# Two attention layers on 8 cores: the steps that only turn a ring of PSUM banks on become two two-column products

### What does this kernel compute?

```
# layer 0 (layer 1: the same with its own weights, a box mask instead of sem and of spatial_mask)
q = x @ Wq;  k = text @ Wk;  v = text @ Wv;  k_ip = ip @ Wk_ip;  v_ip = ip @ Wv_ip
text_out = softmax(q_h @ k_h.T * scale) @ v_h                       # per head
sem      = (softmax(q @ k.T * scale) @ text) @ ip.T * scale         # over all channels
ip_out   = softmax(q_h @ k_ip_h.T * scale + 0.5 * sem) @ v_ip_h * spatial_mask
x        = (text_out + ip_out) @ Wout + bout + x
```

### What was edited?

Each fill step issues two products of the identity with its first two columns, the first signalling that the bank is full and the second that it is free. Before, it issued 1 + N full products of 128 by 128 with N = 2, 10, 1, 1, 1 and 7, in order of time. N no longer has a meaning and is written as 1 everywhere. The order of steps and the banks they get stay as they are.

```diff
-2.oT.0.2 ... 3.kt.0 2.out.0 2.fill.2.304 2.qs.1.1 2.xT.1 2.q.1 3.k.0.0 3.k.0.1 3.k.0.2 3.qs.0.2
+2.oT.0.2 ... 3.kt.0 2.out.0 2.fill.1.304 2.qs.1.1 2.xT.1 2.q.1 3.k.0.0 3.k.0.1 3.k.0.2 3.qs.0.2
...
-3.exp.0.0.2 2.fill.10.90 3.mT.0.1 3.exp.0.1.0 3.exp.0.1.1 3.exp.0.1.2 3.pv.0.0 ...
+3.exp.0.0.2 2.fill.1.90 3.mT.0.1 3.exp.0.1.0 3.exp.0.1.1 3.exp.0.1.2 3.pv.0.0 ...
 3.exp.0.3.0 ... 3.kip 2.fill.1.303 3.pv.0.4
 3.oT.0.0 2.exp.1.0.0 3.oT.0.1 2.exp.1.0.1 3.ks.1.1 3.oT.0.2 3.begin.v.1.0 2.fill.1.305 2.exp.1.0.2 3.qs.1.0 3.hsT.0 3.qs.1.2 2.exp.1.1.0 3.out.0
 2.fill.1.313 3.xT.1 2.exp.1.1.1 3.q.1 ...
...
-2.fill.7.324
+2.fill.1.324
@@
                 elif kind == "fill":
                     t = claim(b, *step)
-                    nc.tensor.matmul(t[:, 0:P], identf, identf, start=True, stop=True).then_inc(full(b, *step), 1)
-                    for n in range(step[1]):
-                        last = nc.tensor.matmul(t[:, 0:P], identf, identf, start=True, stop=True)
-                    last.then_inc(free(b, *step), 1)
+                    nc.tensor.matmul(t[:, 0:2], identf, identf[:, 0:2], start=True, stop=True).then_inc(full(b, *step), 1)
+                    nc.tensor.matmul(t[:, 0:2], identf, identf[:, 0:2], start=True, stop=True).then_inc(free(b, *step), 1)
```

More of the change, by code:

```diff
@@ L79 @@
 2.exp.0.4.0 3.qs.0.3 2.exp.0.4.1 2.ks.1.3 2.exp.0.4.2 1.out.1 2.pv.0.2 2.pv.0.3 2.pv.0.4 2.oT.0.0 1.store.1 2.oT.0.1 2.kip 2.v.1.2 2.residual.0
-2.oT.0.2 3.ctx.0.0 3.ctx.0.1 3.qs.0.0 3.q.0 2.hsT.0 3.ctx.0.2 3.kt.0 2.out.0 2.fill.2.304 2.qs.1.1 2.xT.1 2.q.1 3.k.0.0 3.k.0.1 3.k.0.2 3.qs.0.2
+2.oT.0.2 3.ctx.0.0 3.ctx.0.1 3.qs.0.0 3.q.0 2.hsT.0 3.ctx.0.2 3.kt.0 2.out.0 2.fill.1.304 2.qs.1.1 2.xT.1 2.q.1 3.k.0.0 3.k.0.1 3.k.0.2 3.qs.0.2
 2.max.1.0 2.qs.1.0 2.qs.1.3 2.qs.1.2 2.max.1.8 3.gram.0 3.qs.0.1 2.max.1.2 2.max.1.10 3.tp.0 2.max.1.4 3.tpn.0 2.max.1.6 3.v.0.0 2.max.1.16 2.max.1.18
@@ L84 @@
 3.max.0.16 3.max.0.17 3.mT.0.0 3.begin.v.0.3 3.v.0.2 3.max.0.18 3.max.0.19 3.max.0.12 3.v.0.3 3.exp.0.0.0 3.max.0.13 3.max.0.14 3.max.0.15 3.exp.0.0.1
-3.exp.0.0.2 2.fill.10.90 3.mT.0.1 3.exp.0.1.0 3.exp.0.1.1 3.exp.0.1.2 3.pv.0.0 3.exp.0.2.0 3.exp.0.2.1 3.masked 3.exp.0.2.2 3.ks.1.3 3.ks.0.2 3.pv.0.1
+3.exp.0.0.2 2.fill.1.90 3.mT.0.1 3.exp.0.1.0 3.exp.0.1.1 3.exp.0.1.2 3.pv.0.0 3.exp.0.2.0 3.exp.0.2.1 3.masked 3.exp.0.2.2 3.ks.1.3 3.ks.0.2 3.pv.0.1
 3.exp.0.3.0 3.exp.0.3.1 3.exp.0.3.2 3.pv.0.2 3.extra 3.exp.0.4.0 3.ks.1.0 3.exp.0.4.1 3.exp.0.4.2 3.residual.0 3.pv.0.3 3.kip 2.fill.1.303 3.pv.0.4
```

### What does the profiler show before the change?

One profiled execution on the slowest core, in us unless ns is written; L12 is line 12 of the kernel. 1 busy time (PEld: TensorE's weight loads), 2 busy tenths in 40 slices (PEclk: granted clock), 3 DMA queues, 4 the chain that ended last, 5 costly groups with the idle time before them and its releaser, 6 DMA issues.

```text
span 287.4 us, 7259 instructions; the slowest of 8 cores (283.9 to 287.4 us)
## 1 busy us (share of the span) xinstructions
PE 277.2 (96%) x2850; PEld 243.4 (85%) x2850; DVE 185.2 (64%) x572; ACT 134.6 (47%) x306; POOL 54.6 (19%) x105
## 2 busy tenths in 40 slices
PE   7999999999999989899999999999999999899997
PEld 4798997669999879799999889898888988787875
DVE  3659598660558888644397879562598886019733
ACT  2365326753321866834322777652121376355650
POOL 1804910000283000000490000002470001040000
DMA  6987656476564325214572015514680003651001
GB/s 156 294 304 178 152 60 232 141 253 142 127 163 117 97 82 110 61 43 115 128 163 64 21 24 128 174 39 116 152 196 9 2 3 66 141 130 33 5 5 40
DMA packets 21764, 32.10 MB, mean 112 GB/s; under 512 B 5564, under 2 KB 17306, under 8 KB 21723
## 3 DMA queue, kind: packets, MB, share of 16 engines
q1 hardware_dynamic: 17154, 22.66, 29.2%
q0 software_dynamic: 3552, 7.83, 12.3%
q10 hardware_dynamic: 1024, 1.15, 1.4%
HBM read 11.93 MB, written 0.57 MB: 44 GB/s over the span
## 4 chain that ended last, share of the span: by engine, by line
PE 88%; ACT 5%; DVE 3%; DMA 2%; issue 1%; SPq 1%; DVEq 0%; ACTq 0%
PE ring_banks L1005 46%; PE outputs_pair L1156 10%; PE ring_banks L1133 9%; PE ring_banks L1117 9%; PE ring_banks L1015 6%; PE ring_banks L1201 4%; ACT prob L602 3%; DVE row_max L791 2%; PE ring_banks L1264 2%; PE outputs_pair L1117 2%; DMA q_st<-max_rows 2%; DVE prob L808 1%; ACT rowT L548 1%; SPq L400 1%; PE ring_banks L1246 1%
## 5 line engine op out<-in xcount | busy, mean ns | idle before, releaser
L1133 PE MATMUL ring_banks<-q_st,k_st 103*125 103x224 f32 x240 | 41.4, 287 | 1.3 <-DMA q_st<-max_rows 1.3
L1005 PE MATMUL ring_banks<-w_hi,ctx_hi 128*125 128x320 f32 (+1 forms) x128 | 41.6, 325 | 0.7 <-ACT val L573 0.4
L808 DVE TENSOR_TENSOR prob<-ring_banks,semT 125x448 f32<-125x448 f32 x60 | 34.5, 618 | 8.6 <-PE ring_banks L1133 8.3
L1005 PE MATMUL ring_banks<-w_lo,ctx_hi 128*125 128x320 f32 (+1 forms) x128 | 39.6, 309 | 0.0
L1005 PE MATMUL ring_banks<-w_hi,ctx_lo 128*125 128x320 f32 (+1 forms) x128 | 39.6, 309 | 0.0
L1117 PE MATMUL ring_banks<-k_st,q_st 96*112 96x376 f32 (+1 forms) x130 | 37.4, 356 | 1.4 <-issue 1.3
L1133 PEld LDWEIGHTS ring_banks<-q_st,k_st 103*125 103x125 f32 x240 | 33.8, 188 | 5.7 <-issue 2.7
L602 ACT ACTIVATE prob<-prob 125x448 f32<-125x448 f32 x60 | 32.7, 577 | 12.0 <-DVE prob L808 11.7
L1156 PE MATMUL outputs_pair<-prob,val 125*17 125x112 f32 x1280 | 37.2, 260 | 0.9 <-ACT prob L602 0.5
L796 DVE CUSTOM_DVE_ANT_0 ring_banks<-ring_banks,sem_f 112x298 f32<-112x298 f32 x80 | 37.2, 466 | 0.0
L1156 PEld LDWEIGHTS outputs_pair<-prob,val 125*17 125x17 f32 x1280 | 28.6, 97 | 6.9 <-ACT prob L602 2.8
(11 more groups left out here) (141 smaller groups left out, 472.1 us busy)
## 6 DMA issues: line engine op xcount, KB each, us to landing
ctx_in<-in_ctxT_dram SPq DMA_DIRECT2D x4, 752.0 KB, 5.8
k_st<-k_hi POOLq DMA_DIRECT2D x16, 141.0 KB, 2.9
k_st<-k_hi SPq DMA_DIRECT2D x16, 141.0 KB, 2.6
q_st<-q_hi SPq DMA_DIRECT2D x24, 84.0 KB, 2.3
k_st<-k_hi POOLq DMA_DIRECT2D x16, 94.0 KB, 2.1
k_st<-k_hi SPq DMA_DIRECT2D x16, 94.0 KB, 2.5
q_st<-q_hi SPq DMA_DIRECT2D x24, 56.0 KB, 2.1
wq<-in_Wq_dram SPq DMA_DIRECT2D x2, 576.0 KB, 8.9
```

The lines of the kernel that those rows point to most:

```text
L808: nc.vector.tensor_tensor(prob[0:CT, n % 3, c * GROUP_W:(c + 1) * GROUP_W].rearrange("p (h s) -> p h s", h=4), bank(b, "exp", 0, g, c)[0:C ...
L1005: last = nc.tensor.matmul(dst, *terms[t], start=(t == 0), stop=(t == n - 1))
L1133: last = nc.tensor.matmul(t[0:CT, r * PAIR_W:r * PAIR_W + PAIR_W], k_st[place][0:K_EXP, p, c * CT:c * CT + CT], q_st[place][0:K_EXP, p, :] ...
```

### How fast was the old version?

| | us |
|---|---|
| median of 3 runs | 288.08 (287.7 to 289.01) |
| the profiled execution, its own time | 289.23 |
| its span, slowest core (7) | 287.4 |
| spans of the 8 cores | 283.9 to 287.4 |
| TensorE (PE) busy | 277.2 (96%) |
| TensorE weight loads (PEld) busy | 243.4 (85%) |
| VectorE (DVE) busy | 185.2 (64%) |
| ScalarE (ACT) busy | 134.6 (47%) |
| GpSimd (POOL) busy | 54.6 (19%) |
| chain of work that ended last | PE 88%, ACT 5%, DVE 3%, DMA 2% |
| granted TensorE clock, all cores | 1.000 |

### What happened to the run time?

Change in run time: +0.98%.

The changed kernel took 291.27 us, the median of six executions (290.39 to 296.65), beside 288.03 us for the kernel before. The ratio is 1.0098, with a 95% interval of 1.0075 to 1.012: about 1% slower. The ratios and the counts of spans leave out executions that took over 1.5% more than the fastest of their kernel, or in which a whole die ran longer at a lower clock (of the changed kernel the one of 296.65 us, which the median above includes).

A forecast was written before the change was run, and what follows sets the result against it. TensorE, busy for 96% of the span, was taken to bound the kernel. Credits of 0.6 + 0.2 + 0.2 = 1.0 us off 288.08 gave 287.1 us, range 285.8 to 288.9.

The forecast's parts named there:

- the long step hides about 1.2 us: Eleven identity products from 229.1 us; the transpose behind waits for row maxima until 230.50, so about 1.2 us is waited anyway.
- 0.6 us there: Gain credited at the long step, where scores behind the transpose can come earlier; not the 2.2 us TensorE is relieved of.
- up to 0.2 us at a short step: Repeated product at 243.87 us, 0.24 us on the chain of waits; credited 0.1 to 0.2 us.
- a pair of two-column products: In the short steps: claimed to cost at least nothing and at most what two full products cost.
- The first step: Two repeated products at 194.26 us, 0.45 us on the chain of waits; credited 0.1 to 0.2 us.
- the last step: 1.56 us, until 286.25, beside the store issued at 285.03 that ends the span; credited nothing.
- the judgement on the clock: TensorE idling some 1 us at 229.5 us could drop to 1.2 GHz, costing 3 us, for 291 us; slower 0.12.
- later waits: Waits after the credited places, none named, that may take back some of the 1.0 us gain; no size given.

### Why was the prediction wrong?

The main cause of the measured 1.0% is TensorE's clock. With the long fill step cut from eleven full products to two narrow ones, TensorE idles 0.95 us at about 228 us, and on about half of the cores its granted clock then drops from 2.4 to 1.2 GHz. On the slowest core it stays there from about 229 to 239 us, where groups of 16 products (32 records) take 1.63 us instead of 0.89. Spans at full clock average 286.0 us, as before the change; those with the clock lost average 287.1 to 289.8 us by how much they lost, and 21 of 40 had lost it. Since the time is that of the slowest of eight cores, every execution pays. Cutting the long step alone gave a ratio of 1.011 (1.0065 to 1.0155); putting it back alone gave 0.9985 (0.9944 to 1.0025) with the clock lost on 1 of 64. The idling itself is one way to lose the clock and not the only one: with eleven two-column products in the long step TensorE didn't idle, and the clock was lost on 51 of 72 spans. What held it was work of full products, or wider, in this place.

Point by point:

- The prediction said that the long step hides about 1.2 us of waiting for the last row maximum. That was right: the transpose now waits, with TensorE idle for 0.92 to 0.96 us on all eight cores.
- It credited 0.6 us there and, further on, up to 0.2 us at a short step. Of the cores that kept their clock, one won 0.4 us (35.66 us instead of 36.08 from the long step to the next row-maxima transpose) and two won nothing (36.07 and 36.25 us), as TensorE then waited for a transfer of the stacked keys. With six full products in the long step the eight cores needed 35.63 to 36.09 us, beside 36.00 to 36.12 in the kernel before. Right mechanism, half the size at best.
- It held that a pair of two-column products costs something between nothing and two full products. It costs nearly as much: eleven narrow products took 2.37 us where eleven full ones took 2.46. So the steps that had two products could give next to nothing. The first step, which went from three products to two, was credited 0.1 to 0.2 us and gave 0.01: from its first product to the transpose behind it TensorE took 0.82 us before and 0.81 after, as that transpose now waits 0.32 us for VectorE (core 7 in both).
- It said that the last step is beside the store and worth nothing. Right: the span ends 2.4 us behind the issue of the store in both kernels.
- **The step that failed** is the judgement on the clock. The prediction named the fall behind 1 us of idle time and priced it well, 3 us and 291 us, but took the clock of 1.00 in every stretch so far as a sign that it would hold, and gave a slower kernel a chance of 0.12. The clock of 1.00 was read from a kernel in which the long step stood in just this gap; with the step gone the clock fell on 21 of 40 spans, and spans with a mean clock of 0.988 and 0.982 were 2.4 and 3.8 us longer than those at full clock, on both sides of the 3 us. The Trainium skill, "TensorE: Matmul & The Clock Gate", section "What's actually happening", puts it that "the default state is throttled, and activity releases the throttle". By that, work that computes nothing used can still be what holds the clock; the runs agree, with 15 of 24 spans that lost the clock when the long step alone was cut, and 0 of 48 in the kernel before beside them.
- It said that later waits may take back some of the gain, and named none. One did: in the profiled execution TensorE waits 0.79 to 1.32 us for the transfer of the row maxima at 266 to 271 us, on cores with and without the fall, and the stretch from the transpose to the end grew from 22.3 to 23.3 to 23.8 us. It is not needed for the loss: with the long step cut alone it was absent, and the ratio was 1.011 all the same.

That earliness or later collisions would be the cause is ruled out by the run with six full products in the long step: the transpose came as early as in the changed kernel, 1.43 us behind the step's first product, the idle stretch was gone, the clock was 1.000 on all eight cores of the profiled execution, and over two executions the spans averaged 285.8 us, as before the change. (In two more executions core 3 alone lost clock, with spans of 292.6 and 292.4 us and no trace; the other cores were not longer there either, 286.0 us on average.) That the number of instructions would be it is ruled out by three products of 512 columns, which last 2.6 us: they are only 4 instructions more than the changed kernel has at that step, with the clock lost on 2 of 72, ratio 1.0024 (0.9987 to 1.006).

What stays open is why the row maxima come late in the changed kernel. In its trace a 16 KB piece of instructions moves at that moment (on core 2 from 265.62 to 266.66 us), and one of the 12 pieces of the second transfer lands at 266.72, 0.67 us behind the other eleven. On each of the eight cores the last piece lands 0.03 to 0.13 us behind the end of such a fetch. The Trainium skill, "Runtime: NRT & Kernel Launch", section "Instruction fetch mechanics", says that instructions are refilled in 16 KiB blocks over DMA, at a cost "mostly hidden". The blocks agree with the trace; whether this one held the row is only argued, since in the run with three wide products, which has the same fetch just as close (266.04 to 267.17 us on core 2), all twelve pieces landed together, at 266.36 to 266.47. It was not settled further.

### What carries over to other kernels?

Before dummy or filler work on TensorE is removed, ask what TensorE does in its place: if it idles where the filler stood, the clock of the following microseconds is at stake, and a clock of 1.00 in the trace before says nothing for it, being read with the filler in. Cut filler to the length at which the next real product is ready and no further: here six full products instead of eleven let the next step start as early as it could and lost the clock on 2 of 32 spans, not on 25 of 48. Filler of narrow products was no substitute (eleven of them: 51 of 72). No run shows that the shorter filler made the kernel faster. With eight cores the slowest sets the time, so a clock that is lost on half of the cores is about as dear as one lost on all.

### What did the hardware show that was not expected?

- An idle stretch of 0.95 us was followed by half the clock on 21 of 40 spans, and on the rest by nothing. In the profiled execution an idle stretch of 0.79 to 1.32 us at 266 to 271 us was followed by no fall on any core. So the length of the stretch alone doesn't decide; the runs don't tell what does.
- Two-column products fill TensorE's time in the profile (2.37 us for eleven, PE busy 4.00 of 4.00 us) and still let the clock fall, on 51 of 72 spans, mostly for a shorter time than the idle stretch did. Three products of 512 columns over about the same time held it, on 70 of 72.
- A float32 product against a full 128 by 128 identity takes 0.22 us with 2 columns as with 128 (2.37 and 2.46 us for eleven), and 0.86 us with 512 (2.58 us for three).
